# A graph-attention and mixture-of-experts kernel: GpSimd makes 30 of the 256 coefficient tiles and takes over three elementwise jobs

## The chip, the cores and the metric

The kernel runs on one core of a Trainium2 chip. A core has five engines that run side by side and meet only at semaphores: TensorE (PE: matmuls, and PEld: its weight loads), VectorE (DVE), ScalarE (ACT), GpSimd (POOL) and SyncE (SP, which here only starts transfers). The metric is the time of one execution on the device in microseconds, less is better.

## The reference, cut to what matters

```python
# x: (4096, 128), adj: (4096, 4096) of 0 and 1, about 1 in 1000 set
h      = inlayer2 @ W.T + b                       # W: (128, 128)
logits = (h @ w1 + b1)[:, None] + (h @ w2 + b2)[None, :]
coefs  = softmax(leaky_relu(logits, 0.01) + NEG_BIG * (1 - (adj > 0)), axis=-1)
x      = x + coefs @ layernorm(x)
xf     = layernorm(x)
probs  = softmax(xf @ gate_w + gate_b)            # 8 experts, the best 2 are kept in cw
out    = x + sum over e of cw[:, e] * (gelu(xf @ W1[e] + b1[e]) @ W2[e] + b2[e])
# W1: (8, 128, 256), W2: (8, 256, 128)
```

## The kernel before, in words

The attention runs over eight supertiles of 512 rows of the result; this text calls them S0 to S7. In each, 32 steps k run over the 4096 columns in blocks of 128. Step k makes a coefficient tile of 128 x 512: VectorE takes the larger of a row word in PSUM and a column word, and multiplies by the adjacency mask in bytes (line 1152). TensorE multiplies each tile three times (lines 1425 to 1427), since numbers are kept as a high and a low half in 16 bits, in a ring of five tiles `c`. The factor that only depends on the row of the result cancels in the softmax, so no exponential is taken per element.

Five engines follow programs written out by hand, each in its own fixed order. Within a supertile s:

- VectorE makes the 32 tiles, and between them turns the adjacency of supertile s + 1 in four transposes (`turn`, line 869, behind k = 4, 7, 21 and 27), and does the statistics of supertile s - 1 (`post_a` at k = 6, `post_b` at k = 12, 13, 17 and 18, `post_d` at k = 31). `post_b` at k = 12 waits for `xs_ready`.
- ScalarE copies the sum of s - 1 out of PSUM (`post_a`), scales it (`post_b`, line 692), normalises it (`post_c`), and copies its transpose (`post_d`).
- GpSimd adds the residual (`add_own`, line 570, which tells `xs_ready`), makes a low half (`low_rows`, line 576), and starts the next adjacency load (`load_adj`, line 485, four transfers of 512 KB). There is room for two supertiles' bytes, so load s + 2 waits until all of s is turned.

Ahead of S0 lies a head: the projections, the layernorm of x into `xin` (`normed`, line 646), the maxima over all rows, which take a partition all-reduce on GpSimd (line 499), and the exponentials of rows and columns. The eight matmuls `row_sum` sum `xin` over the rows. In S2 the expert weights are split into halves: ScalarE casts the high ones (lines 779 to 782), VectorE makes the low ones (lines 1179 and 1185). Then SP writes zeros into `sorted_x` (line 419) from a tile `fill` that GpSimd makes. Routing follows in S5 and S7; GpSimd scatters the rows by expert (`place_row`, line 546); behind S7 a tail of 16 dense and 31 sorted expert tiles follows.

Of the kernel before, what the change touches and what calls it, by code (L numbers as in the profile page):

```python
# [30 lines left out]
def gnn_moe_kernel(nc, x, adj, in2, gnn_w, gnn_b, gnn_w1, gnn_b1, gnn_w2, gnn_b2,  # L31
# [51 lines left out]
    with ExitStack() as ctx:  # L83
# [310 lines left out]
        def _(sp):  # L394
            half = NK // 2
            sp.dma_start(W_sb[:], gnn_w).then_inc(small_in, 16)
# [6 lines left out]
            sp.wait_ge(f1row_ready, NB)  # L403
            sp.dma_start(x2[:], x.rearrange("(n p) d -> p n d", p=P)).then_inc(xn_in, 16)
# [50 lines left out]
        def _(pool):  # L455
# [1131 lines left out]
```

## Time and profile before

| what | value |
|---|---|
| median of 3 runs | 448.58 us (448.28 to 449.25) |
| profiled execution, its own time | 448.87 us |
| its span, first to last instruction | 447.0 us |
| mean granted TensorE clock | 0.982 of 2.4 GHz |
| busy: PE, DVE, ACT, POOL | 366.7, 356.4, 199.7, 205.1 us |
| S0 begins (first tile of line 1152), S7 ends | 51.1 us, 298.4 us |

Shares of busy time are means over a head, eight supertiles and a tail that have different limits; the stretches by themselves say more.

### The profile page before, as it was taken

What the parts mean: (1) busy time and instruction counts of PE and PEld (TensorE: products, weight loads), DVE (VectorE), ACT (ScalarE), POOL (GpSimd) and SP (SyncE); (2) the same over time, 40 slices, a digit from 0 to 9 for tenths busy, and PEclk for the clock granted to TensorE, in tenths of its full rate; (3) what the DMA queues carried; (4) which work ended last, traced back from release to release, by engine and by line L of the source; (5) the groups of instructions that cost most, each with busy time, mean ns of one, the idle gap of its engine ahead of it and who ended that gap; (6) DMA issues with size and microseconds to landing.
All of it is one profiled execution on the core that took longest, in us unless ns stands there. A gap on an engine that the chain in (4) does not pass through costs nothing.

```text
span 447.0 us, 7343 instructions
## 1 busy us (share of the span) xinstructions
PE 366.7 (82%) x2446; PEld 191.2 (43%) x2446; DVE 356.4 (80%) x836; ACT 199.7 (45%) x355; POOL 205.1 (46%) x250
## 2 busy tenths in 40 slices
PE   2699599879886888989789889797769799989980
PEld 2693133233422423424134234244456566665650
DVE  0345969599899999999999999977658677765784
ACT  0708797422612212223222131347777766657740
POOL 8930456511211413112117673178005777787791
PEclk9999899999999999999999999998989999999997
DMA  5999999599995699999941110011501233327255
GB/s 182 213 107 105 105 105 106 116 199 174 139 106 47 57 126 195 144 131 149 106 39 54 44 54 30 9 54 44 151 1 56 82 101 100 93 69 213 67 156 144
DMA packets 48598, 46.67 MB, mean 104 GB/s; under 512 B 4801, under 2 KB 44497, under 8 KB 48306
## 3 DMA queue, kind: packets, MB, share of 16 engines
q0 software_dynamic: 21440, 26.19, 46.9%
q1 hardware_dynamic: 26370, 19.99, 16.8%
q8 instruction: 21, 0.34, 0.3%
q10 hardware_dynamic: 752, 0.02, 0.1%
q14 instruction: 15, 0.12, 0.1%
HBM read 82.92 MB, written 13.59 MB: 216 GB/s over the span
## 4 chain that ended last, share of the span: by engine, by line
DVE 45%; PE 25%; DMA 11%; ACT 8%; POOL 5%; issue 4%; SPq 0%; ACTq 0%; DVEq 0%
DVE c L1152 27%; DMA mask<-in_adj 7%; DVE maskT L869 5%; PE bank L1315 3%; DMA share<-in_L_gnn_inlayer 3%; POOL choice_y L561 3%; PE bank L1425 2%; PE bank L1426 1%; PE bank L1427 1%; PE bank L1474 1%; ACT share L646 1%; ACT maskT L741 1%; DVE share L901 1%; DVE st L961 1%; DVE x L1241 1%
## 5 line engine op out<-in xcount | busy, mean ns | idle before, releaser
L1152 DVE SCALAR_TENSOR_TENSOR c<-bank,r_word,maskT 128x512 f32<-128x512 f32 x256 | 176.8, 736 | 10.4 <-issue 5.3
L1425 PE MATMUL bank<-c,Y 128*128 128x512 f16 x256 | 100.9, 394 | 39.1 <-DVE c L1152 37.2
L1426 PE MATMUL bank<-c,Y 128*128 128x512 f16 x256 | 99.7, 389 | 0.0
L1427 PE MATMUL bank<-c,Y 128*128 128x512 f16 x256 | 99.4, 388 | 0.0
L561 POOL DMA_INDIRECT choice_y<-Y,mask x62 | 69.4, 1119 | 44.4 <-DVE Y L1222 27.0
L1425 PEld LDWEIGHTS bank<-c,Y 128*128 128x128 f16 x256 | 24.6, 96 | 116.4 <-DVE c L1152 99.1
L546 POOL DMA_INDIRECT sorted_x<-rows,share x48 | 48.3, 1007 | 32.1 <-DVE share L1112 18.2
L869 DVE STREAM_TRANSPOSE maskT<-mask 128x1024 uint32<-128x1024 uint32 x32 | 39.3, 1231 | 1.5 <-DMA mask<-in_adj 1.5
L1427 PEld LDWEIGHTS bank<-c,Y 128*128 128x128 f16 x256 | 24.6, 96 | 33.8 <-issue 0.8
L1228 DVE SCALAR_TENSOR_TENSOR maskT<-mask,maskT 128x1024 f16<-128x1024 f32 x16 | 21.1, 1318 | 21.3 <-ACT maskT L741 21.3
L576 POOL TENSOR_TENSOR rows<-xn,rows 128x512 f16<-128x512 f32 x5 | 6.3, 1255 | 55.9 <-ACT rows L714 55.9
L1426 PEld LDWEIGHTS bank<-c,Y 128*128 128x128 f16 x256 | 24.9, 97 | 11.9 <-issue 4.2
L806 ACT ACTIVATE g_row<-bank,b1T 128x256 f32<-128x256 f32 x62 | 26.0, 471 | 6.0 <-PE bank L1490 5.8
L485 POOL DMA_DIRECT2D mask<-in_adj x24 | 15.7, 663 | 26.2 <-DVE maskT L869 26.2
L1211 DVE TENSOR_SCALAR g_row<-g_row 128x512 f16<-128x512 f32 x31 | 13.7, 441 | 17.5 <-ACT g_row L806 12.8
L799 ACT ACTIVATE mask<-bank 128x512 f16<-128x512 f16 x31 | 18.5, 598 | 17.6 <-PE bank L1474 15.8
L735 ACT ACTIVATE mask<-bank,b1T 128x512 f32<-128x512 f32 x32 | 21.0, 685 | 11.1 <-PE bank L1414 11.1
L1525 PE MATMUL bank<-w2hl,maskT 128*128 128x128 f16 x128 | 24.1, 229 | 0.0
L1526 PE MATMUL bank<-w2hl,maskT 128*128 128x128 f16 x128 | 23.9, 228 | 0.0
L1527 PE MATMUL bank<-w2hl,maskT 128*128 128x128 f16 x128 | 23.8, 227 | 0.0
L1506 PE MATMUL bank<-w2hl,g_row 128*128 x124 | 22.7, 222 | 0.0
L1508 PE MATMUL bank<-w2hl,g_row 128*128 x124 | 22.4, 219 | 0.0
(231 smaller groups left out, 734.0 us busy)
## 6 DMA issues: line engine op xcount, KB each, us to landing
mask<-in_adj POOLq DMA_DIRECT2D x24, 512.0 KB, 19.8
mask<-in_adj POOLq DMA_DIRECT2D x32, 128.0 KB, 25.4
mask<-sorted_x SPq DMA_DIRECT2D x31, 132.0 KB, 2.2
sorted_x<-share SPq DMA_DIRECT2D x2, 1584.0 KB, 38.2
maskT<-choice_y SPq DMA_DIRECT2D x10, 256.0 KB, 4.6
share<-in_L_gnn_inlayer SPq DMA_DIRECT2D x2, 1024.0 KB, 9.8
share<-in_x POOLq DMA_DIRECT2D x8, 256.0 KB, 11.9
out<-x SPq DMA_DIRECT2D x8, 256.0 KB, 2.7
```

The costliest lines, as they stand in the source:

```text
L546: pool.indirect_dma_start(out=sorted_x, out_offset=bass.IndirectOffsetOnAxis(ap=slot_i[:, v, n:n + 1].bitcast(U32), axis=0), in_=rows[:, n ...
L561: pool.indirect_dma_start(out=choice_y, out_offset=bass.IndirectOffsetOnAxis(ap=xt_id[:, t % XR, i, D:D + 1].bitcast(U32), axis=0), in_=y_ ...
L806: ins = act.activation(h[:, t % 2, f], bank[:, HB[(FIRST + t) % 2], TW * f:TW * f + TW], ACT.Gelu, bias=b1T[:, bass.ds(experts[t] * FC + f ...
L869: dve.transpose(at32v[:, par, PS_ * p:PS_ * p + PS_, :].rearrange("p s w -> p (s w)"), mask32[:, par * NP + p]).then_inc(turned, 1)
L1152: dve.scalar_tensor_tensor(c[:, (s * NK + k) % CR].rearrange("p (s i) -> p s i", i=32), bank[:, WORDS[par], :].rearrange("p (s i) -> p s i ...
L1425: mm(bank[:, par, :], y_hi[:, k], hi, start=(k == 0), stop=False)
L1426: mm(bank[:, par, :], y_hi[:, k], lo, start=False, stop=False)
L1427: mm(bank[:, par, :], y_lo[:, k], hi, start=False, stop=(k == NK - 1)).then_inc(c_used, 1)
L1506: mm(y, hh_, w2h, start=False, stop=False)
L1525: mm(y, hh_, wh, start=False, stop=False)
L1526: mm(y, hh_, wl, start=False, stop=False)
L1527: ins = mm(y, hl_, wh, start=False, stop=(t == TS - 1 and f == FC - 1))
```

## The change

Of the 256 coefficient tiles, 30 move from VectorE to GpSimd: `POOL_K` names them by supertile (none in S0 and S7; 5, 6, 3, 6, 6 and 4 in S1 to S6). GpSimd reads neither PSUM nor the byte layout as VectorE does, so it takes the row word from SBUF, makes the maximum in one instruction, and multiplies in a second by a mask that ScalarE has cast to 16 bits (`own_masks`). GpSimd has a ring of its own of two tiles `cp`, masks have one of two, `mk`. GpSimd also makes `xin` (before: ScalarE) and the low halves of the weights (before: VectorE); the split moves from S2 to S3, and ScalarE now scales the raw weights in place in instructions of their own before it casts the high halves. The second copy of x is loaded behind the first eight adjacency parts, and its room is no longer shared, since `in2T` moves to where the weights will lie. In the head, the transpose of b1 precedes the projections on TensorE, the exponential's table is loaded early by a dummy activation, one `turn` stands before the maxima instead of two, and the row sums are spread over S0. Some small tiles share room with larger ones.

```diff
+    SPLIT_IN = 3
+    CPR = 2
+    POOL_K = ((), (8, 13, 18, 23, 28), (6, 10, 15, 20, 25, 29), (8, 13, 28), (6, 10, 15, 20, 25, 29), (6, 10, 15, 20, 25, 29), (6, 11, 16, 21), ())
...
+        cp = sb("cp", [P, CPR, ST])
+        mk = sb("mk", [P, CPR, ST], F16)
...
-            sp.wait_ge(f1row_ready, NB)
-            sp.dma_start(x2[:], x.rearrange("(n p) d -> p n d", p=P)).then_inc(xn_in, 16)
+            sp.wait_ge(adj_part[7], 64)
+            for v, part in enumerate((slice(0, 2 * TS), slice(2 * TS, NK))):
+                sp.dma_start(x2[:, part], x.rearrange("(n p) d -> p n d", p=P)[:, part]).then_inc(xn_in[v], 16)
...
+            def normed(k0, k1):
+
+                for k in range(k0, k1):
+                    ins = pool.tensor_scalar(xin[:, k], x_j[:, k], mv1[:, k, 0:1], rs1[:, k:k + 1], ALU.subtract, ALU.mult)
+                    if k % 4 == 3:
+                        ins.then_inc(xin_made, 1)
+
+            pool.wait_ge(rs1_ready, 1)
+            normed(0, NK // 2)
             pool.wait_ge(pmax_ready, 1)
             pool.partition_all_reduce(all_max[:], part_max[:], P, RMAX).then_inc(amax_ready, 1)
+            normed(NK // 2, NK)
...
+            def coef(s, k):
+
+                n, coefs[0] = coefs[0], coefs[0] + 1
+                pool.wait_ge(glo_made, s)
+                need(pool, c_used, late_free(n, P_TILES, CPR))
+                pool.tensor_scalar(cp[:, n % CPR], g_row[:, s * ST:s * ST + ST], r_word[:, k:k + 1], None, ALU.max).then_inc(cp_max, 1)
+                pool.wait_ge(cp_max, n + 1)
+                pool.wait_ge(mk_ready, n + 1)
+                pool.tensor_tensor(cp[:, n % CPR], cp[:, n % CPR], mk[:, n % CPR], ALU.mult).then_inc(cp_ready, 1)
...
+            for s in range(1, AIDED + 1):
+                if s > 1:
+                    coef(s, POOL_K[s][0])
+                    if s + 2 < NS:
+                        load_adj(s + 2, s % 2)
+                coef(s, POOL_K[s][1])
+                add_own(s - 1)
+                if s == SPLIT_IN:
+                    pool.wait_ge(whi_made, 1)
+                    pool.tensor_tensor(w1l, w1raw, w1h, ALU.subtract).then_inc(wsplit, 1)
+                    low_rows(s - 1)
...
+                else:
+                    for k in POOL_K[s][2:4]:
+                        coef(s, k)
+                    low_rows(s - 1)
+                    for k in POOL_K[s][4:]:
+                        coef(s, k)
...
+            for k in POOL_K[AIDED + 1][:2]:
+                coef(AIDED + 1, k)
             pool.wait_ge(filled, 48)
             pool.wait_ge(slot_ready, 1)
             half = CH * TS - 2
             for n in range(CH * TS):
+                if n in (4, 8):
+                    coef(AIDED + 1, POOL_K[AIDED + 1][1 + n // 4])
                 place_row(0, n)
...
+            def own_masks(s, n1):
+
+                while masks[0] < len(P_TILES) and P_TILES[masks[0]][0] == s and masks[0] < n1 + P_BEFORE[s]:
+                    n, masks[0] = masks[0], masks[0] + 1
+                    k = P_TILES[n][1]
+                    act.wait_ge(turned, (s + 1) * NP)
+                    need(act, cp_ready, n + 1 - CPR)
+                    act.activation(by_sub(mk[:, n % CPR]), at[:, s % 2, :, k // 4, k % 4, :], ACT.Copy).then_inc(mk_ready, 1)
...
-                    if p == 1 and s == 2:
+                    if p == 1 and s == SPLIT_IN:
...
-                    dve.scalar_tensor_tensor(
-                        c[:, (s * NK + k) % CR].rearrange("p (s i) -> p s i", i=32),
-                        bank[:, WORDS[par], :].rearrange("p (s i) -> p s i", i=32), r_word[:, k:k + 1],
-                        at[:, par, :, k // 4, k % 4, :], ALU.max, ALU.mult).then_inc(c_ready, 1)
+                    if k not in POOL_K[s]:
+                        n, made[0] = made[0], made[0] + 1
+                        need(dve, c_used, late_free(n, V_TILES, CR))
+                        dve.scalar_tensor_tensor(by_sub(c[:, n % CR]), by_sub(bank[:, WORDS[par], :]), r_word[:, k:k + 1],
+                                                 at[:, par, :, k // 4, k % 4, :], ALU.max, ALU.mult).then_inc(c_ready, 1)
```

```order
L496 DMA mask<-in_adj 32x4x1024 x32
L499 ISA
L499 ISA all_max<-part_max 128x3 [waits pmax_ready]
L506 ISA
L506 TENSOR_SCALAR gate_sb<-gate_sb 128x8 [waits late_in]
L508 CAST gate_hl<-gate_sb 128x8 [waits w_step]
L510 TENSOR_TENSOR gate_hl<-gate_sb,gate_hl 128x8 [waits w_step]
L485 DMA mask<-in_adj 32x16x1024 [waits turned]
```

and is now this (L519 is `normed`, L526 the all-reduce, L533 the low halves of the rows, L503 `load_adj`):

```order
L514 DMA mask<-in_adj 32x4x1024 x32
L519 TENSOR_SCALAR share<-share,oT,rs 128x128 [waits rs1_ready]
L519 TENSOR_SCALAR share<-share,oT,rs 128x128 x15
L526 ISA
L526 ISA all_max<-part_max 128x3 [waits pmax_ready]
L519 ISA
L519 TENSOR_SCALAR share<-share,oT,rs 128x128 x16
L533 TENSOR_TENSOR Y<-rows,Y 128x4x128 [waits yh_made]
L503 DMA mask<-in_adj 32x16x1024 [waits turned]
```

The first swap stood directly behind the loads and now stands behind 16 instructions that need the layernorm's statistics; the second swap precedes work of S0.

On ScalarE, where the weights are split, the start of S2 read as follows (L680 and L682 are `post_a`, L692 is `post_b`):

```order
L680 ACTIVATE oT<-bank 128x512 [waits c_used]
L682 ACTIVATE empty<-bank,ident,steep_e 128x512 [waits n_ready]
L779 ACTIVATE w1h<-share 128x2048 [waits w_in]
L780 ACTIVATE w2hl<-share 128x16x128
L782 ACTIVATE b2hl<-share 1x1024 [waits b2_in]
L692 ACTIVATE xs<-bank,rinv 128x128 [waits xs_ready,rinv_ready]
```

and the start of S3 reads now (L755 and L757 are `post_a`, L750 the masks, L767 `post_b`):

```order
L755 ACTIVATE oT<-bank 128x512 [waits c_used]
L757 ACTIVATE empty<-bank,ident,steep_e 128x512 [waits n_ready]
L750 ACTIVATE mk<-maskT 128x512 [waits cp_ready,turned] x2
L860 ACTIVATE share<-share 128x2048 [waits w_in]
L861 ACTIVATE share<-share 128x2048
L863 ACTIVATE share<-share 1x1024 [waits b2_in]
L865 ACTIVATE wts<-share 128x2048 [waits w_scaled]
L867 ACTIVATE wts<-share 128x16x128 [waits w_scaled]
L869 ACTIVATE share<-share 1x1024 [waits w_scaled]
L767 ACTIVATE xs<-bank,rinv 128x128 [waits xs_ready,rinv_ready]
```

Three instructions ahead of `post_b` became eight.

On GpSimd, from the end of S2 into S4 (its load 5, `fill` made by L584 and L586, `add_own`, `low_rows`, load 6), this stood before:

```order
L485 DMA mask<-in_adj 32x16x1024 [waits turned]
L485 DMA mask<-in_adj 32x16x1024 x3
L584 MEMSET share 128x3168 [waits wsplit]
L586 IOTA share 128x24 [waits pool_step]
L570 TENSOR_TENSOR x<-x,xs 128x512 [waits att_ready]
L576 TENSOR_TENSOR rows<-xn,rows 128x4x128 [waits xtok_ready]
L485 DMA mask<-in_adj 32x16x1024 [waits turned]
```

and now, from `add_own` in S3 into S4 (L582 `add_own`, L588 `low_rows`, L619 to L626 the weights' low halves, L571 and L574 the two instructions of a coefficient tile, L627 and L629 `fill`):

```order
L582 TENSOR_TENSOR x<-x,xs 128x512 [waits xn_in1,att_ready]
L619 TENSOR_TENSOR wts<-share,wts 128x2048 [waits whi_made]
L588 TENSOR_TENSOR rows<-xn,rows 128x4x128 [waits xtok_ready]
L622 TENSOR_TENSOR wts<-share,wts 128x16x128 [waits whi_made]
L571 TENSOR_SCALAR cp<-g_row,r_word 128x512 [waits c_used,glo_made]
L574 TENSOR_TENSOR cp<-cp,mk 128x512 [waits mk_ready,cp_max]
L626 TENSOR_TENSOR share<-share 1x1024 [waits wsplit,b2_hi]
L627 MEMSET share 128x3168
L629 IOTA share 128x24 [waits pool_step]
L571 TENSOR_SCALAR cp<-g_row,r_word 128x512 [waits c_used,glo_made]
L574 TENSOR_TENSOR cp<-cp,mk 128x512 [waits mk_ready,cp_max]
L503 DMA mask<-in_adj 32x16x1024 [waits turned]
```

An adjacency load stood directly behind `low_rows`; now the splits, `fill` and two coefficient tiles lie between.

## Rows read from the trace of the kernel before

**Rows 1.** Page, part 4: shares of the chain that ended last, by line.

```profile
DVE c L1152 27%; DMA mask<-in_adj 7%; DVE maskT L869 5%; PE bank L1315 3%; DMA share<-in_L_gnn_inlayer 3%; POOL choice_y L561 3%; PE bank L1425 2%; PE bank L1426 1%; PE bank L1427 1%; PE bank L1474 1%; ACT share L646 1%; ACT maskT L741 1%; DVE share L901 1%; DVE st L961 1%; DVE x L1241 1%
```

**Rows 2.** Windows of S1, S2, S3, S5, S6: length, then busy us (instructions) of PE, PEld, DVE, ACT, POOL, granted clock, DMA share, GB/s.

```profile
86.40:115.60 29.20, 24.35 (x125) 9.92 (x126) 28.83 (x53) 7.63 (x15) 8.31 (x11) 1.00 1.09 201
115.60:150.50 34.90, 26.35 (x130) 9.67 (x128) 33.25 (x59) 11.03 (x17) 5.48 (x8) 1.00 0.79 73
150.50:178.10 27.60, 25.02 (x130) 10.17 (x128) 27.36 (x51) 6.50 (x14) 7.93 (x9) 1.00 1.12 146
205.60:238.80 33.20, 27.74 (x162) 10.69 (x160) 32.65 (x77) 7.98 (x16) 6.72 (x7) 1.00 0.76 87
238.80:268.00 29.20, 25.56 (x129) 9.95 (x127) 28.96 (x56) 7.27 (x12) 21.26 (x24) 1.00 0.15 50
```

**Rows 3.** Groups of VectorE in S3: count, busy us and mean ns, idle before.

```profile
L1152 DVE SCALAR_TENSOR_TENSOR c<-bank,r_word,maskT 128x512 f32<-128x512 f32 x33 | 22.5, 735 | 0.2
L869 DVE STREAM_TRANSPOSE maskT<-mask 128x1024 uint32<-128x1024 uint32 x4 | 4.9, 1232 | 0.0
```

**Rows 4.** Groups of GpSimd on tiles of 128 x 512, whole run.

```profile
L570 POOL TENSOR_TENSOR x<-x,xs 128x512 f32<-128x512 f32 x5 | 6.4, 1275 | 34.3 <-ACT xs L692 28.5 <-DMA x<-in_x 5.8
L616 POOL TENSOR_TENSOR x<-x,maskT 128x512 f32<-128x512 f32 x3 | 5.5, 1845 | 0.2
L606 POOL COPY x<-xs 128x512 f32<-128x512 f32 x1 | 0.6, 617 | 0.0
```

**Rows 5.** Timeline of the head: start, duration, idle before and its releaser.

```profile
34.27 0.18 ACT L639 ACTIVATE b1T<-bank 128x16 f32<-128x16 f32 x1 [14.12 <-PE bank L1326]
36.12 0.35 DVE L885 RECIPROCAL rs<-sd 128x32 f32<-128x32 f32 x1 [8.20 <-ACT sd L641]
39.79 0.39 POOL L499 PARTITION_ALL_REDUCE all_max<-part_max  x1 [13.65 <-DVE part_max L898]
48.25 0.27 POOL L506 TENSOR_SCALAR gate_sb<-gate_sb 128x8 f32<-128x8 f32 x1 [8.07 <-issue]
44.89 0.20 DVE L914 COPY rows<-u_col 128x32 f32<-128x32 f32 x1 [2.20 <-ACT u_col L653]
51.08 1.41 DVE L1152 SCALAR_TENSOR_TENSOR c<-bank,r_word,maskT 128x512 f32<-128x512 f32 x2
```

**Rows 6.** Groups of VectorE in S2 (the second of L1179's two is like it).

```profile
L1179 DVE SCALAR_TENSOR_TENSOR w1l<-share,w1h 128x512 f16<-128x512 f32 x4 | 2.7, 674 | 0.0
```

**Rows 7.** Timeline of ScalarE in S2.

```profile
117.71 1.91 ACT L779 ACTIVATE w1h<-share 128x2048 f16<-128x2048 f32 x1
121.31 1.04 ACT L782 ACTIVATE b2hl<-share 1x1024 f16<-1x1024 f32 x1
123.16 1.14 ACT L692 ACTIVATE xs<-bank,rinv 128x128 f32<-128x128 f32 x4 [0.80 <-DVE rinv L941]
136.47 0.63 ACT L714 ACTIVATE rows<-xn 128x512 f16<-128x512 f32 x1
```

**Rows 8.** Timeline of GpSimd in S3.

```profile
150.49 2.76 POOL L584 MEMSET share<- 128x3168 f32 x1
169.49 1.16 POOL L576 TENSOR_TENSOR rows<-xn,rows 128x512 f16<-128x512 f32 x1 [10.54 <-ACT rows L714]
```

**Rows 9.** Line 485 in two windows (loads 4 and 6): issues, then landing.

```profile
L485 POOL DMA_DIRECT2D mask<-in_adj x4: 642/642/665, 113.0 to 115.0; - x4
DMA to landing us min/median/max: 12.4/18.8/25.3
...
L485 POOL DMA_DIRECT2D mask<-in_adj x4: 642/643/665, 175.5 to 177.4; - x4
DMA to landing us min/median/max: 12.9/21.1/29.7
```

**Rows 10.** Timeline: the last scattered row, and TensorE's first sorted tile.

```profile
311.83 0.97 POOL L546 DMA_INDIRECT sorted_x<-rows,share  x1 [0.31 <-issue]
323.02 0.39 PE L1474 MATMUL bank<-ident,mask 128*128 128x128 f16 x4
```

More of the change, by code:

```diff
@@ L78, in gnn_moe_kernel @@
     AIDED = 5
+    SPLIT_IN = 3
+    CPR = 2
+    POOL_K = ((), (8, 13, 18, 23, 28), (6, 10, 15, 20, 25, 29), (8, 13, 28), (6, 10, 15, 20, 25, 29), (6, 10, 15, 20, 25, 29), (6, 11, 16, 21), ())
+    TILES = [(s, k) for s in range(NS) for k in range(NK)]
+    V_TILES = [t for t in TILES if t[1] not in POOL_K[t[0]]]
+    P_TILES = [t for t in TILES if t[1] in POOL_K[t[0]]]
+    P_BEFORE = [sum(t[0] < s for t in P_TILES) for s in range(NS)]
+    V_BEFORE = [sum(t[0] < s for t in V_TILES) for s in range(NS)]
     ITEMS = [("dense", j) for j in range(FIRST)] + [("tile", t) for t in range(NT)] + [("dense", j) for j in range(FIRST, ND)]
@@ L211, in gnn_moe_kernel @@
         gr = share1[:, :]
+        all_rows, before32 = (gr[:, w:w + P] for w in (P, 2 * P))
         lg = gr[:, 0:256].rearrange("p (n e) -> p n e", e=E)
@@ L254, in gnn_moe_kernel @@
         xj_in = [sem(f"xj_in{i}") for i in range(2)]
-        xn_in = sem("xn_in")
+        xn_in = [sem(f"xn_in{i}") for i in range(2)]
         w_in = sem("w_in")
@@ L298, in gnn_moe_kernel @@
         w_step = sem("w_step")
+        w_scaled = sem("w_scaled")
         wsplit = sem("wsplit")
@@ L388, in gnn_moe_kernel @@
         CHOOSE = 12
+        at = maskT[:].rearrange("p r s b i e -> p r s b e i")
+        by_sub = lambda w: w.rearrange("p (s i) -> p s i", i=32)
+        late_free = lambda n, tiles, ring: NK * tiles[n - ring][0] + tiles[n - ring][1] + 1 if n >= ring else 0
         block = ctx.enter_context(nc.Block())
@@ L522, in _ @@
             pool.wait_ge(pool_step, 8)
-            pool.affine_select(out=before32[:], in_=before32[:], compare_op=ALU.is_ge, fill=0.0, base=-1,
+            pool.affine_select(out=before32, in_=before32, compare_op=ALU.is_ge, fill=0.0, base=-1,
                                pattern=[[1, P]], channel_multiplier=-1).then_inc(pool_step, 1)
@@ L641, in _ @@
             act.activation(sd1[:], mv1[:, :, 1], ACT.Sqrt, bias=eps[:]).then_inc(sd1_ready, 1)
-            def normed(k0, k1):
-                for k in range(k0, k1):
-                    act.activation(xin[:, k], x_j[:, k], ACT.Identity, bias=nmrs[:, k:k + 1],
-                                   scale=rs1[:, k:k + 1]).then_inc(xin_made, 1)
-            act.wait_ge(nmrs_ready, 1)
-            normed(0, NK // 2)
+            act.activation(warm[:], eps[:], ACT.Exp)
             act.wait_ge(bias_ready, 1)
@@ L1319, in _ @@
                 turn_in2(b)
+            pe.wait_ge(late_in, 16 * 5)
+            pe.transpose(bank[:, 3, 0:E * FC], b1_sb, ident[0:E * FC, 0:E * FC]).then_inc(b1_ready, 1)
             pe.wait_ge(in2t_act, NB)
```

191 lines of the change are left out of this document (100 added, 91 removed).

## The prediction

> **What bounds the kernel now.** I first read the chain that ended last: the tiles of line 1152 hold 27% of it, more than any other line, and the transposes of line 869 come next on VectorE with 5% [rows 1]. A share of the whole does not say what a saved tile is worth, so next came the windows of the supertiles. In S1, S3, S5 and S6 VectorE is busy for all but 0.2 to 0.6 us of the stretch, while TensorE is busy 24.35 to 27.74 of 29 to 33 us and GpSimd at most 8.3, save in S6, where it scatters [rows 2]. So VectorE sets the length, and TensorE is close behind: in S3, which holds nothing but attention, it wants 25.02 of 27.60 us. I use the mean of S1 and S3, 24.7 us, as the floor that TensorE sets. The groups of S3 give the prices on VectorE: 33 tiles take 22.5 us, 0.68 each, and a transpose 1.23 [rows 3].
>
> **The change part by part.** *A tile on GpSimd.* Before, it made no such tile. Its multiplication is near the residual of the same size, 1.28 us, which ran beside VectorE's tiles. The maximum reads one tile, between nothing and that 1.28; the nearest row is a copy at 0.62, and I take 0.75 [rows 4]. So a tile costs c = 2.0, with semaphores 2.1, and the bounds are 1.3 and 4.0 (both at the price of line 616, 1.85 mean, and a little more). Six tiles, a load's four issues (4 x 0.64 = 2.6 [rows 9]), residual and low half (1.3 + 1.2) make 6 x 2.1 + 5.1 = 17.7 us, below 24.7. GpSimd becomes the bound at c = 3.3. The masks on ScalarE cost 0.63 each, as the cast of that size does [rows 7]; at most six, 3.8 us, beside 6.5 busy of 27.6 in S3 [rows 2].
>
> *Head, S0.* The square root of the statistics stood behind the copy of b1, which waited 14.12 us for TensorE; its reciprocal followed at 36.12 [rows 5]. Now b1 is transposed ahead of the projections, so the reciprocal comes at about 28.7. GpSimd then makes 16 rows `xin`, 0.35 each (between 0.2, for a small instruction, and 0.45), until 34.2. The swap of its code comes behind these: before, the second swap showed as 8.07 us idle with nothing to wait for, and the first lay hidden in the 13.65 us wait for the maxima [rows 5]. So now 34.2 + 8.07 + 0.39 = 42.7 instead of 40.18, 2.5 later; bounds are a swap of 0 and one of 13.65. The Trainium skill (GPSIMD Engine Reference, 2.1 Instruction dispatch) gives 5.95 us for such a swap; by it the all-reduce would end 2.1 us sooner, at 40.6, and this loss would be gone; the row shows 8.07 and decides. From the exponentials at 44.89 to the first tile at 51.08 lie 6.19 us of VectorE's work, and a transpose less stands ahead of the exponentials and one more behind, so part of the 2.5 is made up: the first tile at about 52.6, +1.5. S0 lasts 35.3 us (51.08 to 86.40) against 27.60 of S3, so much of it is waiting that absorbs this, and ScalarE no longer has 16 normalisations there. S1 begins later by 0 to 1.5; I take **+0.4**.
>
> *S1:* five tiles of 0.68, **-3.4**; 25.8 is left, above the floor.
>
> *S2:* eight splits go, 2 x 2.7 = 5.4 [rows 6], six tiles 4.1, and the 1.65 us in which VectorE was idle, since x is loaded earlier and the adjacency alone. From 34.9 that leaves 23.8, below the floor of 24.7: **-10.2**. From here TensorE is behind VectorE by part of the ring.
>
> *S3:* three tiles, **-2.0**. But the split comes ahead of `post_b` on ScalarE and has become twice as long. In S2 the first cast began at 2.1 us of the stretch and the third ended at 6.75: 4.64 us [rows 7]. Now two masks come first (1.3), then scaling and casting, 9.3, then `post_b` 1.14 and the residual on GpSimd 1.28: 2.1 + 1.3 + 9.3 + 1.1 + 1.3 = 15.1 us, and 1.2 more because TensorE ends S2 late (an estimate: a third of five tiles of 0.68). VectorE wants `xs_ready` behind 12 tiles and two transposes, 12 x 0.68 + 2 x 1.23 = 10.6. It stalls 16.3 - 10.6 = **5.7**. Queued behind that is the rest: `low_rows`, which waited until 19.0 of the stretch [rows 8], comes at 24.0; then the low half of w2, four tiles of 1.2, then tile 28, at 32.2. TensorE would want it at about 31.0, so **+1.2**. S3 sums to **+4.9**.
>
> *S4* was 27.5 long (178.1 to 205.6 [rows 2]). Six tiles less put it at the floor, -2.8. At its start GpSimd still owes the third low half (about 2, between ScalarE's 1.04 for that shape [rows 7] and two residuals), `fill` (2.76 [rows 8]) and then tiles 6 and 10 with a load between: tile 10 comes at 11.7 or so, wanted at 9.6. With **+2.1**, **-0.7**.
>
> *S5:* six tiles, -4.1, and +0.5 for tiles that GpSimd makes late. Load 6 was started at 175.5, ahead of S4, and landed at 207.1, the last of it 29.7 us behind its issue, beside the writing of zeros; it is first turned 3.3 us into S5 [rows 9], that is, it had under 2 us to spare. Now it is issued behind a tile that is itself late, at 7 to 9 us of S4, and lands 34.3 (load 4's 25.3) to 38.7 us (29.7) behind S4's start; wanted at 26.8 + 3.3 = 30.1. A wait of 4.2 to 8.6; I take 5.0, towards the low end, since the zeros come earlier too. **+1.4**. Loads 4 and 5 slip as well, but S3's stall covers the one, and the other has a stretch of over 32 us.
>
> *S6:* four tiles, -2.7, and +0.4 for two of them between scattered rows: **-2.3**. *S7 and the tail:* the last scattered row ends at 312.8 and TensorE takes the first sorted tile 10.2 us later [rows 10]; some 3 us of delay are covered, **0**. If that cover is gone, each us costs one.
>
> The sum is 0.4 - 3.4 - 10.2 + 4.9 - 0.7 + 1.4 - 2.3 = **-9.9**. The profiled execution took 448.87 us around its span of 447.0, 0.3 above the median of 448.58; so 448.6 - 9.9 = **438.7 us**.
>
> **The rivals.** *The stalls of S3 and S5 don't come.* For it: VectorE may run ahead of TensorE by a ring before `xs_ready`, and the transfers may share better than in rows 9. Against it: the split's length is read from rows of the same shapes. Without 5.7, 1.2 and 5.0 the time is 426.8.
>
> *The swap is hidden.* The first swap cost nothing before; if the code is brought in while GpSimd makes `xin`, the all-reduce runs as soon as the maxima are there, and these come up to 3 us sooner. S1 begins about 2 us sooner instead of 0.4 later: 436.3. Against it: the second swap began only once the work ahead was over [rows 5].
>
> *Slower: GpSimd's tile costs c = 4.* Line 616, a multiplication of the same form, took 1.85 us in the mean, against 1.28 of line 570, which did run beside line 1152 [rows 4]. With both instructions at 2.0, three supertiles of six tiles are bound by GpSimd at 6 x 4.0 + 5.1 = 29.1, 4.4 above the floor, and each tile behind the wait for the ring: 438.7 + 3 x 4.4 = 451.9. The side turns at c = 3.9. The Trainium skill (GPSIMD Engine Reference, 1 Specifications and 4.1 Engine selection) speaks for it: GpSimd shares its way to SBUF with VectorE, and contends with VectorE's instructions of two SBUF inputs; an elementwise job of two inputs is about twice as slow there, and belongs on VectorE. Line 570 agrees with the second half (1.28 against 0.68), and shows no contention, since line 1152 reads one of its tiles from PSUM.
>
> *No change* would take stalls of 10 us in all beyond mine, as with every load late by as much as load 6.
>
> **How the numbers follow.** 0.2%, or 0.9 us, is about what a measurement of this kernel can tell from no change. The likeliest course, 433 to 444 by its own bounds (the head by 3, c by 2, the two waits by 4), has 0.52. The stalls that don't come have 0.17, the hidden swap 0.12, GpSimd as the bound 0.13, no change 0.06. Faster is 0.52 + 0.17 + 0.12 = 0.81, same 0.06, slower 0.13. The range leaves out the slow case and half of the fastest: 427 to 448.
>
> **What would show it.** Right: GpSimd's two instructions near 0.75 and 1.28; the first tile near 52.6, the all-reduce near 42.7 behind an idle of about 8; S2 near 24.7 long with VectorE waiting for `c_used`; in S3 an idle of some 6 us on VectorE released by GpSimd's residual; in S5 one released by the adjacency's load. Wrong: a multiplication above 1.9; an all-reduce before 40; S3 shorter than before; VectorE busy throughout S4 and S5; TensorE waiting for GpSimd's tiles in S2.

## The result: 4.3% slower

The changed kernel took 468.11 us in the median (466.99 to 469.95), against 448.91 for the kernel before on the same chips: a ratio of 1.0429, interval 1.0389 to 1.0469. I had forecast 438.7 us and 427 to 448.

The windows of the changed kernel, cut at the first coefficient tile of each supertile (line 1238 now), answer to [rows 2]. The columns are those named there; the first row is S0 and the last holds S7 and the tail.

```profile
58.30:101.80 43.50, 35.54 (x110) 12.97 (x110) 26.51 (x37) 22.52 (x44) 29.25 (x32) 0.84 0.78 104
101.80:128.60 26.80, 24.49 (x122) 10.60 (x123) 26.59 (x48) 10.16 (x20) 23.25 (x32) 0.94 1.09 157
128.60:156.00 27.40, 24.65 (x127) 10.46 (x125) 24.36 (x44) 9.61 (x20) 19.08 (x17) 1.00 0.85 76
156.00:189.40 33.40, 26.12 (x131) 11.84 (x132) 25.76 (x47) 17.00 (x23) 23.23 (x16) 0.95 0.70 64
189.40:218.30 28.90, 24.66 (x127) 10.48 (x125) 24.41 (x45) 10.14 (x21) 24.33 (x21) 1.00 0.92 133
218.30:255.10 36.80, 28.70 (x160) 12.31 (x160) 31.18 (x70) 11.96 (x23) 21.35 (x19) 0.91 1.03 125
255.10:287.70 32.60, 26.26 (x131) 11.70 (x132) 27.50 (x51) 9.35 (x16) 25.43 (x24) 0.95 0.09 29
287.70:466.40 178.70, 147.93 (x1425) 95.03 (x1423) 131.63 (x355) 101.24 (x171) 111.83 (x107) 0.96 0.30 90
```

VectorE is no longer busy all through S2 to S6: 3.0 to 7.6 us of each are idle. GpSimd is busy for 19 to 24 us in S2 to S5, where it was busy for 5 to 8. Set beside the forecast, in us against the kernel before:

| stretch | forecast | measured |
|---|---|---|
| up to the first tile of S1 | +0.4 | 101.8 - 86.4 = +15.4 |
| S1 | -3.4 | 26.8 - 29.2 = -2.4 |
| S2 | -10.2 | 27.4 - 34.9 = -7.5 |
| S3 | +4.9 | 33.4 - 27.6 = +5.8 |
| S4 | -0.7 | 28.9 - 27.5 = +1.4 |
| S5 | +1.4 | 36.8 - 33.2 = +3.6 |
| S6 | -2.3 | 32.6 - 29.2 = +3.4 |
| S7 and the tail | 0 | 178.7 - 179.0 = -0.3 |
| span | -9.9 | 466.4 - 447.0 = +19.4 |

Over half of the miss lies ahead of S1. The timelines of the head answer to [rows 5]: first GpSimd (line 519 makes `xin`, 526 is the all-reduce, 533 the low halves of the rows), then VectorE (981 ends the maxima, 984 takes them up again), then TensorE.

```profile
28.90 12.47 POOL L519 TENSOR_SCALAR share<-share,oT,rs 128x128 f32<-128x128 f32 x16 [2.76 <-DVE rs L971]
47.93 0.38 POOL L526 PARTITION_ALL_REDUCE all_max<-part_max  x1 [6.56 <-issue]
56.41 12.49 POOL L519 TENSOR_SCALAR share<-share,oT,rs 128x128 f32<-128x128 f32 x16 [8.09 <-issue]
68.87 1.15 POOL L533 TENSOR_TENSOR Y<-rows,Y 128x512 f16<-128x512 f32 x1
```

```profile
33.72 0.18 DVE L981 TENSOR_REDUCE part_max<-nf 128x1 f32<-128x32 f32 x1
48.35 0.16 DVE L984 TENSOR_TENSOR tmp<-c 128x1 f32<-128x1 f32 x1 [14.45 <-POOL all_max L526]
58.31 4.04 DVE L1238 SCALAR_TENSOR_TENSOR c<-bank,r_word,maskT 128x512 f32<-128x512 f32 x6
```

```profile
59.20 0.59 PE L1501 MATMUL bank<-c,Y 128*128 128x512 f16 x1 [13.81 <-DVE c L1238]
70.08 0.61 PE L1501 MATMUL bank<-c,Y 128*128 128x512 f16 x1 [5.59 <-POOL Y L533]
```

The maxima were known at 33.90, 5.9 us sooner than the kernel before began its all-reduce (39.79, [rows 5]). VectorE then waited 14.45 us, since GpSimd first had to finish 16 rows at 0.78 each and then swap its code (6.56). Behind the all-reduce came a second swap (8.09) and 16 more rows, and only then, at 68.87, the low half that TensorE needed for its fifth tile.

The groups of GpSimd answer to [rows 4]: line 571 is the maximum of a coefficient tile, line 574 its multiplication.

```profile
L571 POOL TENSOR_SCALAR cp<-g_row,r_word 128x512 f32<-128x512 f32 x30 | 46.9, 1564 | 1.6 <-PE bank L1503 1.4
L574 POOL TENSOR_TENSOR cp<-cp,mk 128x512 f32<-128x512 f32 x30 | 34.7, 1157 | 22.8 <-ACT mk L750 20.9
L519 POOL TENSOR_SCALAR share<-share,oT,rs 128x128 f32<-128x128 f32 x32 | 25.0, 802 | 10.8 <-issue 8.1 <-DVE rs L971 2.8
```

A tile costs 1.56 + 1.16 = 2.72 us, where I took 2.0. The multiplication was priced well; the maximum cost twice what I took, and more than the upper bound that I gave it. Ahead of the multiplications GpSimd also waited 20.9 us in all, in eight places, for the masks of ScalarE, where I had taken no wait. In three places, 2.4 us together, TensorE then waited for a tile that had itself waited longer for its mask; no run takes this loss away by itself.

### The profile page after: what moved, and what is told of

It reads as the page before. It is cut to its first block, busy times and chain, and to the rows that moved or that the text cites. A ratio compares the mean times of both kernels' runs of the same rounds, so it can differ in the third digit from the quotient of the medians.

```text
span 466.4 us, 7486 instructions
## 1 busy us (share of the span) xinstructions
PE 370.6 (79%) x2446; PEld 198.7 (43%) x2446; DVE 339.2 (73%) x796; ACT 207.6 (45%) x357; POOL 317.0 (68%) x345
## 4 chain that ended last, share of the span: by engine, by line
PE 31%; POOL 20%; DVE 19%; issue 12%; DMA 9%; ACT 7%; ACTq 0%; POOLq 0%
DVE c L1238 9%; DMA mask<-in_adj 6%; POOL share L519 5%; POOL cp L574 3%; POOL cp L571 3%; PE bank L1501 3%; DMA share<-in_x 3%; PE bank L1503 3%; PE bank L1502 3%; PE bank L1550 2%; PE bank L1582 2%; ACT maskT L816 2%; PE bank L1564 2%; DVE share L984 2%; DVE maskT L955 2%
## 5 line engine op out<-in xcount | busy, mean ns | idle before, releaser
L1238 DVE SCALAR_TENSOR_TENSOR c<-bank,r_word,maskT 128x512 f32<-128x512 f32 x226 | 156.8, 737 | 21.6 <-PE bank L1503 14.8
L1501 PE MATMUL bank<-c,Y 128*128 128x512 f16 x226 | 92.5, 409 | 40.5 <-DVE c L1238 34.3
L653 POOL DMA_INDIRECT choice_y<-Y,mask x62 | 66.8, 1077 | 43.0 <-DVE Y L1292 26.2
L1502 PE MATMUL bank<-c,Y 128*128 128x512 f16 x226 | 91.7, 406 | 0.0
L1503 PE MATMUL bank<-c,Y 128*128 128x512 f16 x226 | 91.3, 404 | 0.0
L1501 PEld LDWEIGHTS bank<-c,Y 128*128 128x128 f16 x226 | 22.4, 99 | 89.8 <-DVE c L1238 48.3
L638 POOL DMA_INDIRECT sorted_x<-rows,share x48 | 47.0, 978 | 14.2 <-issue 13.6
L574 POOL TENSOR_TENSOR cp<-cp,mk 128x512 f32<-128x512 f32 x30 | 34.7, 1157 | 22.8 <-ACT mk L750 20.9
L571 POOL TENSOR_SCALAR cp<-g_row,r_word 128x512 f32<-128x512 f32 x30 | 46.9, 1564 | 1.6 <-PE bank L1503 1.4
L955 DVE STREAM_TRANSPOSE maskT<-mask 128x1024 uint32<-128x1024 uint32 x32 | 39.4, 1232 | 4.4 <-DMA mask<-in_adj 4.4
L1503 PEld LDWEIGHTS bank<-c,Y 128*128 128x128 f16 x226 | 22.5, 100 | 32.4 <-issue 5.6
L1502 PEld LDWEIGHTS bank<-c,Y 128*128 128x128 f16 x226 | 22.6, 100 | 24.3 <-issue 7.7
L519 POOL TENSOR_SCALAR share<-share,oT,rs 128x128 f32<-128x128 f32 x32 | 25.0, 802 | 10.8 <-issue 8.1
L1601 PE MATMUL bank<-wts,maskT 128*128 128x128 f16 x128 | 24.7, 232 | 0.0
L1602 PE MATMUL bank<-wts,maskT 128*128 128x128 f16 x128 | 24.6, 231 | 0.0
L1603 PE MATMUL bank<-wts,maskT 128*128 128x128 f16 x128 | 24.6, 231 | 0.0
L1501 PE MATMUL bank<-cp,Y 128*128 128x512 f16 x30 | 12.0, 399 | 14.4 <-POOL cp L574 14.4
## 6 DMA issues: line engine op xcount, KB each, us to landing
mask<-in_adj POOLq DMA_DIRECT2D x32, 128.0 KB, 25.6
```

The costliest lines, as they stand in the source:

```text
L519: ins = pool.tensor_scalar(xin[:, k], x_j[:, k], mv1[:, k, 0:1], rs1[:, k:k + 1], ALU.subtract, ALU.mult)
L571: pool.tensor_scalar(cp[:, n % CPR], g_row[:, s * ST:s * ST + ST], r_word[:, k:k + 1], None, ALU.max).then_inc(cp_max, 1)
L574: pool.tensor_tensor(cp[:, n % CPR], cp[:, n % CPR], mk[:, n % CPR], ALU.mult).then_inc(cp_ready, 1)
L638: pool.indirect_dma_start(out=sorted_x, out_offset=bass.IndirectOffsetOnAxis(ap=slot_i[:, v, n:n + 1].bitcast(U32), axis=0), in_=rows[:, n ...
L653: pool.indirect_dma_start(out=choice_y, out_offset=bass.IndirectOffsetOnAxis(ap=xt_id[:, t % XR, i, D:D + 1].bitcast(U32), axis=0), in_=y_ ...
L955: dve.transpose(at32v[:, par, PS_ * p:PS_ * p + PS_, :].rearrange("p s w -> p (s w)"), mask32[:, par * NP + p]).then_inc(turned, 1)
```

## The experiments

Each kernel was timed in three rounds beside the kernel before (447.3, 447.4 and 448.6 us for the first, second and third four); the last had one run. "xin on ScalarE" below means the first edit. The table has the lengths of the supertiles, from the first tile of each to that of the next on VectorE's timeline, in us, and the time with its ratio to the kernel before. Between groups, which ran in part on different chips, the ratios compare better than the times. S7 and the tail, which are not in the table, took 178.5 to 181.5 us in the profiled executions though no edit touches them, so a small gain is better read from the lengths. Some expectations give lengths on TensorE's timeline, which differ from these by up to 1.6 us.

| kernel | S0 begins | S0 | S1 | S2 | S3 | S4 | S5 | S6 | time, ratio (interval) |
|---|---|---|---|---|---|---|---|---|---|
| before | 51.1 | 35.3 | 29.2 | 34.9 | 27.6 | 27.5 | 33.2 | 29.2 | 448.6 |
| changed | 58.3 | 43.5 | 26.8 | 27.4 | 33.4 | 28.9 | 36.8 | 32.6 | 468.1, 1.043 (1.039 to 1.047) |
| xin on ScalarE | 44.2 | 33.0 | 32.9 | 27.4 | 33.1 | 28.9 | 36.8 | 33.6 | 450.4, 1.007 (1.004 to 1.011) |
| all-reduce first | 45.3 | 56.9 | 26.8 | 27.4 | 33.4 | 28.8 | 35.7 | 33.3 | 466.1, 1.043 (1.037 to 1.050) |
| no tiles on GpSimd | 58.6 | 42.2 | 29.0 | 27.4 | 30.2 | 27.4 | 34.9 | 29.1 | 461.2, 1.035 (1.028 to 1.041) |
| load ahead of tile | 58.1 | 42.9 | 26.9 | 25.6 | 33.4 | 29.0 | 34.2 | 32.6 | 463.3, 1.039 (1.033 to 1.046) |
| xin on ScalarE, split cut | 44.2 | 33.0 | 32.8 | 27.4 | 27.6 | 30.9 | 36.1 | 32.4 | 445.9, 0.998 (0.995 to 1.001) |
| xin on ScalarE, S6 bare | 44.1 | 33.0 | 31.9 | 27.7 | 33.1 | 28.9 | 36.9 | 29.1 | 446.3, 0.998 (0.995 to 1.001) |
| all four | 45.4 | 33.0 | 31.8 | 26.4 | 27.0 | 30.7 | 34.2 | 29.1 | 439.0, 0.983 (0.978 to 0.987) |
| all four, no tiles | 43.7 | 33.0 | 35.5 | 27.8 | 27.4 | 27.4 | 35.4 | 29.1 | 442.4, 0.988 (0.983 to 0.992) |
| all four, S4 bare | 44.0 | 32.8 | 32.7 | 27.4 | 27.0 | 27.4 | 36.8 | 29.1 | 439.5, 0.981 (0.976 to 0.985) |
| the same, load 6 in S3 | 44.5 | 33.0 | 32.4 | 26.6 | 27.0 | 27.8 | 33.1 | 29.1 | 434.4, 0.970 (0.966 to 0.974) |
| S4 bare, x behind load 2 | 44.4 | 33.0 | 40.1 | 25.6 | 27.0 | 27.4 | 36.9 | 29.1 | 443.6, 0.989 (0.985 to 0.994) |
| the last three together | 44.3 | 32.8 | 39.4 | 25.6 | 27.0 | 27.8 | 33.1 | 29.1 | 440.6, 0.982 (0.975 to 0.988) |

**xin on ScalarE.** The rows `xin` go back to where they were made before; the new head stays.

```diff
-            normed(0, NK // 2)
...
-            normed(NK // 2, NK)
...
+                    ins = act.activation(xin[:, k], x_j[:, k], ACT.Identity, bias=nmrs[:, k:k + 1], scale=rs1[:, k:k + 1])
```

> The rows xin go back to ScalarE as before the change (16 ahead of the exponentials, 16 behind the first row words); all else is the changed kernel. Theory A (GpSimd's price of xin, 0.80 us a row, 25.0 us in all, and where it stands make 15 of the 19 us): the all-reduce ends near 35, the first coefficient tile comes near 45 to 47 instead of 58.3, S0 lasts about 35 us instead of 43.4, and the time is 445 to 450 us. Rival B (the swaps of GpSimd's code make it, whatever stands beside them): the swap of about 7 us stays in front of the all-reduce and one of 8 behind it, the first tile comes at 52 or later, and the time is above 455. Rival C (the loss is in S2 to S6, by tiles and waits): within 3 us of 468.

Its timelines: GpSimd in the head, VectorE's first tile, and VectorE's first transpose of S1.

```profile
34.06 0.39 POOL L519 PARTITION_ALL_REDUCE all_max<-part_max  x1 [7.80 <-DVE part_max L985]
43.07 1.16 POOL L525 TENSOR_TENSOR Y<-rows,Y 128x512 f16<-128x512 f32 x1 [8.63 <-DVE Y L1012]
44.17 2.07 DVE L1242 SCALAR_TENSOR_TENSOR c<-bank,r_word,maskT 128x512 f32<-128x512 f32 x3
88.09 1.25 DVE L957 STREAM_TRANSPOSE maskT<-mask 128x1024 uint32<-128x1024 uint32 x1 [4.82 <-DMA mask<-in_adj]
```

Theory A held, with a time at the upper end of what it gave (450.4 against 445 to 450). Both swaps lie inside waits for VectorE (7.80 and 8.63 us) and cost nothing that shows, and the first tile comes 6.9 us sooner than in the kernel before, which is what the new head gives. S1 takes 3.7 of it back: load 2 is now late by 4.82. Against the changed kernel the head gives 14.1 us and S0 10.5, S1 takes 6.1 back, and the time falls by 17.7.

**All-reduce first.** GpSimd's 32 rows stand behind the all-reduce.

```diff
-            normed(0, NK // 2)
             pool.wait_ge(pmax_ready, 1)
             pool.partition_all_reduce(all_max[:], part_max[:], P, RMAX).then_inc(amax_ready, 1)
-            normed(NK // 2, NK)
+            normed(0, NK)
```

> All 32 rows xin stay on GpSimd but stand behind the all-reduce; nothing else moves. Theory A (the price counts): the all-reduce ends near 35 and the first tile comes near 46, but the 32 rows at 0.80 end at 35 + 8 + 25.6 = 68.6 as late as in the changed kernel (69), the low halves of the values wait behind them, TensorE stalls in S0 for some 20 us, and the time stays at 465 to 469. Rival B (only the order around the swaps counts): the 10 us that the first tile gains are kept and the time is 455 to 459.

GpSimd's timeline in this kernel:

```profile
35.18 0.39 POOL L524 PARTITION_ALL_REDUCE all_max<-part_max  x1 [8.97 <-DVE part_max L980]
44.75 24.84 POOL L519 TENSOR_SCALAR share<-share,oT,rs 128x128 f32<-128x128 f32 x32 [9.18 <-issue]
69.56 1.14 POOL L532 TENSOR_TENSOR Y<-rows,Y 128x512 f16<-128x512 f32 x1
```

The first tile came at 45.3, 13 us sooner, and S0 took all of it back (56.9 long): the low half of the rows is made at 69.56, as late as at 68.87 in the changed kernel. Theory A held: the order around the swaps is not the cause; 24.84 us of work on GpSimd in front of S0's low halves is.

**No tiles on GpSimd.**

```diff
-    POOL_K = ((), (8, 13, 18, 23, 28), (6, 10, 15, 20, 25, 29), (8, 13, 28), (6, 10, 15, 20, 25, 29), (6, 10, 15, 20, 25, 29), (6, 11, 16, 21), ())
+    POOL_K = ((), (), (), (), (), (), (), ())
```

> All 256 coefficient tiles are made by VectorE, so no masks and no tiles of GpSimd; everything else is the changed kernel (an adjacency load is so no longer behind a tile). Theory A with the measured price of 2.72 us a tile: the tiles' waits in S2, S4, S6 and the late loads cost more than the tiles give: S1 29, S2 28, S3 32, S4 27.5, S5 33, S6 29, in sum 8 us less than the changed kernel, 459 to 462. The prediction's view (30 tiles are worth 0.68 us each less small waits): 475 or more.

As theory A has it: without the 30 tiles the changed kernel is 7 us faster in the median (by the ratios 0.8%, with intervals that overlap; S1 to S6 are 7.9 us shorter). VectorE at 27.4 in S2 and S4 is not slower than with GpSimd's aid. S6 loses its added waits; S3 and S5 lose about half of what they had grown by, and VectorE still waits 2.68 us for the residual in S3 and 1.67 for the load in S5.

**Load ahead of tile.**

```diff
-                    coef(s, POOL_K[s][0])
                     if s + 2 < NS:
                         load_adj(s + 2, s % 2)
+                    coef(s, POOL_K[s][0])
```

> Each adjacency load is issued ahead of the first coefficient tile of its supertile instead of behind it; nothing else moves. Theory A: the wait of 4.4 us for the load in S5 goes, and the first tile of S2, S4 comes 2.6 us later, which lengthens the wait of TensorE for it: the net is 465 to 468, with S5 4 us shorter. Rival: the load is late for another reason (the zeros share its queue), the wait in S5 stays above 3 us and the time is 468 to 470.

S5's wait for the load fell from 4.43 us (below) to 2.16, and S5 and S2 became 2.6 and 1.8 shorter. So each theory held by half: the place of the load made part of the wait, and 2.16 us of it stayed. The gain of 4.8 us in the median is larger than I expected, as S2, which I took to lose, gained; by the ratios it is 0.4%, with intervals that overlap.

**Xin on ScalarE, split cut.** In S3 one piece of the split follows each of `post_b`, `post_std` and `post_c`, and tile 28 stands ahead of w2's low half.

```diff
-                    if p == 1 and s == SPLIT_IN:
+                    if s == SPLIT_IN and p in (2, 3, 4):
```

> On top of the kernel with xin on ScalarE (450.4 us, 1.0074 of before): in S3 the split of the weights on ScalarE is cut in three, one piece behind post_b, one behind post_std, one behind post_c, and tile 28 stands ahead of w2's low half on GpSimd. Theory A (the split ahead of post_b makes the wait of 5.0 us for xs_ready in S3, and it adds to the rest): S3 goes from 32.2 to 27 to 29 us on TensorE, time 445 to 448. Rival (something else, a tile of GpSimd or the load, is late just behind and takes the wait's place): S3 stays above 31 and the time within 1.5 us of 450.4.

S3 went from 33.1 to 27.6, and S4 from 28.9 to 30.9, as GpSimd's low half of w2 and `fill` now reach further into it: S4's first tile on GpSimd is done 8.3 us into S4 (173.44), where it was 6.3 (195.71). Theory A, with a third of the gain given back.

**Xin on ScalarE, S6 bare.** `POOL_K[6] = ()`.

> On top of the kernel with xin on ScalarE: the four coefficient tiles of S6 go back to VectorE; the scattered rows are so no longer parted by tiles. Theory A (in S6 TensorE waits 6.1 us for GpSimd's tiles, which stand between scattered rows): S6 goes from 32.9 to 29.2 us, time 446 to 448. Rival (GpSimd's scatter is what is late, and the tail waits for it instead): S6 gains, the tail loses, time 449 to 451.

S6 fell from 33.6 to 29.1 and the time by 4.1 us, and nothing came back in the tail: theory A.

**All four** (the first edit, the load ahead of the tile, the split cut, S6 bare), and **all four, no tiles.**

> xin on ScalarE, loads ahead of the first tile, the split in three pieces behind post_b, S6 without tiles of GpSimd; 26 tiles stay on GpSimd in S1 to S5. Theory A (these four places are separate losses): 450.4 - 4 - 3 - 3.5 = 440, between 437 and 443, faster than before (447.3 on that chip). Rival (the adjacency's transfers bound S1 to S6 once the rest is gone): S1 stays at 33.6, later supertiles show waits for loads, and the time is 445 or more.

> As the one before, but all 256 tiles on VectorE, so nothing is left of the aid of GpSimd for tiles. Theory A (at 2.72 us a tile with no buffer to spare, tiles on GpSimd give at most what VectorE and TensorE differ by, 2 to 3 us in S2, S4 and S5, and take as much in waits): within 3 us of the one before, S2, S4 27.4 us each. The prediction's view (each tile gives 0.68 where VectorE bounds): 8 to 12 us slower than the one before.

The four places add up, as theory A has it, and beat the kernel before by 1.75%. With everything mended, the remaining 26 tiles are worth at most 3.4 us (439.0 against 442.4; the intervals overlap). By the lengths S1, S2 and S5 are shorter with them and S4 is 3.3 longer. Of the 4.3 us between the two profiled spans 2.7 lie in S7 and the tail, where neither kernel has a tile on GpSimd, and in S5 the kernel without tiles waits 2.15 us for its load, so that even this much is not shown to be theirs. It is about what theory A allowed, and far below the 26 x 0.68 = 17.7 of a tile's price on VectorE.

**S4 bare**, **load 6 in S3**, **x behind load 2** and these **together** (e9 to e12 in the expectations), all on top of the four. The first line below is load 6, ahead of w2's low half; the others are x.

```diff
+                    load_adj(s + 3, 1 - s % 2)
...
-            sp.wait_ge(adj_part[7], 64)
+            sp.wait_ge(adj_in[0], 64)
```

> On top of the kernel with all four edits (439.0 us, 0.9825 of before, S4 32.3 us long): S4's six tiles go back to VectorE too, 20 tiles stay on GpSimd. Theory A (in S4 GpSimd still owes w2's low half, fill and a load before its first tile, so TensorE waits for GpSimd's tiles): S4 goes to 27.4 to 28.5 and the time to 434 to 436. Rival (the wait moves on: S5's load was hidden by the long S4 and is late by as much): S5 grows by 3 to 4 and the time is 438 to 440.

> As the one before, and load 6 is issued in S3, ahead of w2's low half, instead of behind fill at the start of S4. Theory A (load 6 is late because it stands behind GpSimd's work): the wait for the adjacency in S5 goes wholly, S5 is 31 to 33 us, 1 to 4 us less than the kernel before, 432 to 435. Rival (the zeros on the other queue hold it back): no change.

> As e9, and the second copy of x is loaded behind load 2 instead of beside it. Theory A (load 2, the first to be late in S1 once the head is short, shares the transfer engines with 2 MB of x): the wait in S1 of about 4 to 6 us goes, S1 from 32.6 to 27 to 29 us, time 3 to 5 us below e9. Rival (x itself is then late for the residual, or load 3 behind it): S1 gains 4, a wait for x or load 3 takes it back in S1 or S2, and the time is within 1.5 us of e9.

> e9, e10 and e11 together. Theory A (separate places, gains add): 428 to 432 us, 0.96 of before. Rival (transfers bound S1 to S5 as a whole): not under 433.

S4 bare gained 3.3 us in S4 and lost 2.6 in S5: the rival held, the load was only uncovered, and VectorE waits 4.34 us for it there. With load 6 issued at 161.61 instead of 169.17 that wait is gone, S5 is 33.1, and the time is **434.4 us**, 3.0% below the kernel before and the best here. The rows are VectorE's wait and GpSimd's issue with S4 bare, then the issue with load 6 in S3:

```profile
201.04 1.25 DVE L961 STREAM_TRANSPOSE maskT<-mask 128x1024 uint32<-128x1024 uint32 x1 [4.34 <-DMA mask<-in_adj]
169.17 2.61 POOL L505 DMA_DIRECT2D mask<-in_adj  x4
...
161.61 2.61 POOL L505 DMA_DIRECT2D mask<-in_adj  x4 [2.09 <-DVE maskT L962]
```

Moving x behind load 2 failed: GpSimd's residual of S1 then waits 10.97 us for x, in a row of its timeline:

```profile
100.15 1.26 POOL L574 TENSOR_TENSOR x<-x,xs 128x512 f32<-128x512 f32 x1 [10.97 <-DMA x<-in_x]
```

S1 grew to 40.1, and the three together suffer the same, so the times of theory A fell for e11 and e12. Its cause held: with x behind load 2, VectorE no longer waits for load 2 in S1 (6.13 us with S4 bare), so it is x beside it that makes this load late. But x is then late itself, by more than the rival foresaw. Which order spares both waits stays open.

**What a tensor_scalar costs.** The maximum takes a constant, and a row `xin` only subtracts; both change what is computed.

```diff
-ins = pool.tensor_scalar(xin[:, k], x_j[:, k], mv1[:, k, 0:1], rs1[:, k:k + 1], ALU.subtract, ALU.mult)
+ins = pool.tensor_scalar(xin[:, k], x_j[:, k], mv1[:, k, 0:1], None, ALU.subtract)
...
-pool.tensor_scalar(cp[:, n % CPR], g_row[:, s * ST:s * ST + ST], r_word[:, k:k + 1], None, ALU.max)
+pool.tensor_scalar(cp[:, n % CPR], g_row[:, s * ST:s * ST + ST], 0.5, None, ALU.max)
```

> The changed kernel with two of GpSimd's instructions made simpler, which alters what is computed: the maximum of a coefficient tile takes a constant in place of the column word, and xin loses its multiplication (only the mean is subtracted). Theory A (a price per column and per operation, 3.05 ns, as 0.78 us for 128 columns with two operations and 1.56 us for 512 with one): the maximum stays at 1.5 to 1.6 us and a row xin falls to 0.40 to 0.45 us; the second half of xin then ends some 11 us sooner and the time is about 455. Rival (the price is that of reading a scalar of its own for each partition): the maximum falls to 0.6 to 1.2 us, a row xin stays above 0.6.

Groups of GpSimd in this kernel:

```profile
L571 POOL TENSOR_SCALAR cp<-g_row 128x512 f32<-128x512 f32 x30 | 44.7, 1490 | 2.2 <-PE bank L1503 2.0
L519 POOL TENSOR_SCALAR share<-share,oT 128x128 f32<-128x128 f32 x32 | 18.6, 605 | 11.4 <-issue 8.5 <-DVE rs L971 2.8
```

The rival fell: the scalar of each partition costs 0.07 of 1.56 us. Theory A was right on that and wrong on the form: one operation on 128 columns takes 18.6 / 32 = 0.58 us, not 0.40 to 0.45. Between 0.58 at 128 columns and 1.49 at 512 lie 2.4 ns a column, over a fixed 0.28 us (an estimate, from these two shapes and across a subtraction and a maximum); the second operation, with its scalar, adds 0.20 for 128 columns. With rows of 0.58 each half of `xin` took 3.1 to 3.2 us less, the first tile came 2.9 us sooner (55.5) and S0 was 3.5 shorter (40.0), as the account of the head below has it; the one run took 461.2 us, not the 455 expected, since a row fell by 0.20 where I took 0.33 to 0.38.

## Why the prediction was wrong

**The head (forecast +0.4, measured +15.4) is the step that failed,** in the sentence "GpSimd then makes 16 rows `xin`, 0.35 each (between 0.2, for a small instruction, and 0.45)". A row cost 0.78, as much in the first half, where VectorE was busy for 2 us (12.47 / 16, from 28.90), as in the second, where it was busy for 9 (12.49 / 16, from 56.41), so it is the price of the instruction and no contention. From that follow 7.0 us on the all-reduce, of which a shorter swap than I took (6.56) gave 1.5 back. [rows 5] spoke against 0.35: there GpSimd's tensor_scalar took 0.27 us for 8 columns, which left 0.08 for 120 more and a second operation. The second failure is what I left out: I costed the first 16 rows and the swap ahead of the all-reduce, but not the second 16 and the second swap behind it, though the order shown in the section on the change has both, directly ahead of the low halves (L533) for which TensorE waits in S0. I had put S0's length down to waiting that absorbs; it took 8.2 us more. That the two together made the loss is shown by xin on ScalarE (17.7 us gained in the median, 3.6% by the ratios), by all-reduce first (nothing gained) and by the cheaper rows of the last kernel. What the new head gives was forecast about rightly: GpSimd, released by the reciprocal, began its rows at 28.90, where I took 28.7.

The swap itself was read rightly as a wait without a releaser: 6.56 and 8.09 us where work stood ahead of it. The Trainium skill's 5.95 us (GPSIMD Engine Reference, 2.1 Instruction dispatch) is below each of these.

**The price of a tile** was the next: 2.72 us against 2.0, all of it in the maximum, whose bound "between nothing and that 1.28" was false. I reasoned that one input costs less than two, and took a copy for the nearest row. The Trainium skill says in the same section that I cited (GPSIMD Engine Reference, 4.1 Engine selection) that jobs of one input run at about the line's rate there; the 1.56 us of line 571 against 1.16 for two inputs in line 574 contradicts it here. The copy, also of one input and 512 columns, took 0.62 us [rows 4], so it is this instruction that is dear, and not the number of its inputs that decides.

With 2.72 (and 0.1 of semaphores) six tiles, a load, the residual and the low half make 6 x 2.8 + 5.1 = 21.9 us, still below the floor of 24.7. So the rival "GpSimd's tile costs c = 4" was not what happened: GpSimd would be the bound only from c = 3.3. It was late in places, not busy throughout: S4 is the nearest, 24.33 of 28.90.

**The waits of S3 and S5 were right.** The rows in which they show, VectorE's `post_b` in S3 and its first transpose of load 6 in S5:

```profile
172.65 0.87 DVE L1044 BATCH_NORM_STATS2 st<-x 128x6 f32<-128x128 f32 x4 [4.96 <-POOL x L582]
...
227.21 1.25 DVE L955 STREAM_TRANSPOSE maskT<-mask 128x1024 uint32<-128x1024 uint32 x1 [4.43 <-DMA mask<-in_adj]
```

I had forecast 5.7 and 5.0. In the kernel with the split cut, S3 became shorter by 5.5 us; with the load issued ahead of the tile or in S3, S5 became shorter by 2.6 and 3.7. The length of S5 was not right: it came out 2.2 us above the forecast, which has 4.1 off for six tiles. With load 6 in S3 that wait is gone, and S5 with its six tiles on GpSimd is 33.1 us, as long as in the kernel before without (33.2): the tiles gave nothing there.

**S6 was right in mechanism and too small in size.** I took 0.4 for tiles between scattered rows. TensorE waited 6.1 us for two of them, by its own timeline, and GpSimd's shows why (line 638 is a scattered row):

```profile
271.50 0.40 PE L1501 MATMUL bank<-cp,Y 128*128 128x512 f16 x1 [1.59 <-POOL cp L574]
279.55 0.40 PE L1501 MATMUL bank<-cp,Y 128*128 128x512 f16 x1 [4.50 <-POOL cp L574]
```

```profile
275.51 1.15 POOL L638 DMA_INDIRECT sorted_x<-rows,share  x1 [0.30 <-issue]
276.69 1.57 POOL L571 TENSOR_SCALAR cp<-g_row,r_word 128x512 f32<-128x512 f32 x1
278.35 1.15 POOL L574 TENSOR_TENSOR cp<-cp,mk 128x512 f32<-128x512 f32 x1
```

Tiles 16 and 21 each stand behind four scattered rows, some 1.3 us a row, and TensorE takes the tile as soon as it is made. Taking S6's tiles away gave 4.5 us there.

**S1, S2 and S4** gave 1.0, 2.7 and 2.1 less than forecast. TensorE's floor is reached in none of them (26.8, 27.4 and 28.9 against 24.7); with tiles bare, S2 and S4 are 27.4 on VectorE alone. So with the load behind the first tile nothing of S2's 7.5 us came from tiles; it came from the splits that left VectorE (5.4) and from the load that was no longer late (VectorE waited 1.51 us for it before). With the load ahead of the tile S2 is 25.6. The term that failed here is the whole 0.68 us for each tile moved: S1 gave 2.4 of 3.4, S2 to S5 nothing that shows in the changed kernel, and TensorE waited 14.4 us in all for tiles of GpSimd, 6.1 of them in S6.

## What to carry to other kernels

Price work that moves to an engine by an instruction of the same operation and form on that engine; where the trace has none, an instruction with fewer inputs is no upper bound. Follow everything that stands in the receiving engine's order until the next value that another engine waits for, not only up to the first: here the second half of the moved work cost as much as the first. And an engine with 20 us to spare in a stretch can still be late at every point where its fixed order puts a long job or a transfer's issue ahead of a small one that is wanted; moving one load (5.1 us) or splitting one job (4.5) gave no less than 26 moved tiles (3.4 at most).

## What the runs showed of the hardware

GpSimd's tensor_scalar with one operation took 0.58 us for 128 columns and 1.49 for 512, its multiplication of two tiles 1.16 us for 512 columns; a row `xin` took 0.78 us with VectorE mostly idle and mostly at work. The swap of its code took 6.56 to 9.18 us where it stood behind work, and nothing that shows where a wait of 7.8 us or more covered it.

TensorE's granted clock was 0.84 of full speed over S0 of the changed kernel, where it had waited 13.81 us for the first tile and 5.59 for the fifth: it was 0.50, the lower of its two levels (1.2 and 2.4 GHz), from 59.2 to 65.1 and from 68.5 to 75.3, and 1.00 from there to the end of S0. It was 1.00 over S0 with xin on ScalarE, in windows with the columns as above:

```profile
44.20:77.20 33.00, 31.55 (x113) 12.11 (x111) 25.86 (x37) 26.34 (x54) 18.04 (x18) 1.00 1.12 114
77.20:110.10 32.90, 26.61 (x122) 11.56 (x123) 26.80 (x48) 10.18 (x20) 23.34 (x32) 0.84 1.10 177
```

Its busy time for the same work was 35.54 against 31.55 us, so part of S0's loss is the lower level. The second row is S1 of that kernel: the clock was 0.50 for 3.4 us from 78.6, behind a hole of 2.2 us, and for 6.9 us from 88.8, where the late load 2 had left TensorE a hole of 4.3 us. In the kernel before a hole of 2.2 us at the same turn (85.0 to 87.2) was followed by no fall, so the hole next to it does not tell by itself whether the clock falls.
